# Graph layer with residual and layer norm on eight cores: the first eight blocks of the operands as single pieces, at most two of them in flight

## What was changed

Blocks 0 to 7 are now pieces of one block, and from the third on such a piece is issued only when the piece two before it has landed. Blocks 0 to 3 have x and adj apart in memory and in two transfers each, as block 0 had; ScalarE makes their x_hi, VectorE their adj_hi. Blocks 4 to 7 go in one transfer each and through the code of the pieces of two blocks (`hi` and `lo` made for the whole piece, TensorE waits for `lo`). The two positions counted in pieces move on by two, so that weight, bias and residual follow the same blocks as before. On the host the rows of blocks 0 to 3 are laid out anew.

```diff
--- before.py
+++ after.py
@@ -35,15 +35,17 @@
 DMA = 16
 
 
-SINGLES = 2 * KB
+OPENING = 2 * KB
+IN_FLIGHT = 2
+SINGLES = 4 * KB
 PIECES = [(b, b + 1) for b in range(SINGLES)] + [(b, b + KB) for b in range(SINGLES, BLOCKS, KB)]
 RAW_BLOCKS = 12
 PART_BLOCKS = 8
 END_PIECES = 2
 X, ADJ = 0, 1
 MAIN_PIECES = len(PIECES) - END_PIECES
-WEIGHT_AFTER = 10
-RESIDUAL_AFTER = 13
+WEIGHT_AFTER = 12
+RESIDUAL_AFTER = 15
 WARM_COLUMNS = 256
 WARM_UP = 28
 WARM_AFTER_X = 10
@@ -72,8 +74,8 @@
     identity = nc.dram_tensor("identity", [P, P], FP32, kind="ExternalInput").ap()
     out = nc.dram_tensor("out", [ROWS, FEATURES], FP32, kind="ExternalOutput").ap()
 
-    first_block = operands[0:P].rearrange("p (s j) -> (p s) j", s=2).rearrange("(s p) j -> s p j", s=2)
-    single_blocks = operands[P:SINGLES * P].rearrange("(k p) (s j) -> p k s j", p=P, s=2)
+    opening_blocks = operands[0:OPENING * P].rearrange("p (s j) -> (p s) j", s=2).rearrange("(k s p) j -> p k s j", s=2, p=P)
+    single_blocks = operands[OPENING * P:SINGLES * P].rearrange("(k p) (s j) -> p k s j", p=P, s=2)
     double_blocks = operands[SINGLES * P:].rearrange("(c p b) (s j) -> p c b s j", p=P, b=KB, s=2)
     weight_blocks = weight.rearrange("(k p) f -> p k f", p=P)
     x_tiles = x_rows.rearrange("(t p) f -> p t f", p=P)
@@ -116,7 +118,7 @@
         agg = ctx.enter_context(nc.psum_tensor("agg", [P, FBLOCKS, ROWS], FP32))
         acc = ctx.enter_context(nc.psum_tensor("acc", [P, TILES, FEATURES], FP32))
 
-        first_x_landed = sem("first_x_landed")
+        opening_x_landed = [sem(f"opening_x_landed{i}") for i in range(OPENING)]
         landed = [sem(f"landed{i}") for i in range(len(PIECES))]
         weight_landed = sem("weight_landed")
         bias_landed = sem("bias_landed")
@@ -131,7 +133,6 @@
         table_loaded = sem("table_loaded")
         x_hi_ready = sem("x_hi_ready")
         x_lo_ready = sem("x_lo_ready")
-        first_adj_hi_ready = sem("first_adj_hi_ready")
         adj_hi_ready = sem("adj_hi_ready")
         adj_lo_ready = sem("adj_lo_ready")
         hi_ready = sem("hi_ready")
@@ -172,15 +173,17 @@
                 if behind > RAW_BLOCKS:
 
                     before = piece_of(behind - 1 - RAW_BLOCKS)
-                    if before < SINGLES:
+                    if before < OPENING:
                         sp.wait_ge(adj_lo_ready, before + 1)
                     else:
-                        sp.wait_ge(lo_ready, before - SINGLES + 1)
-                if i == 0:
-                    sp.dma_start(raw[:, 0, X], first_block[X]).then_inc(first_x_landed, DMA)
-                    sp.dma_start(raw[:, 0, ADJ], first_block[ADJ]).then_inc(landed[0], DMA)
+                        sp.wait_ge(lo_ready, before - OPENING + 1)
+                if IN_FLIGHT <= i < SINGLES:
+                    sp.wait_ge(landed[i - IN_FLIGHT], DMA)
+                if i < OPENING:
+                    sp.dma_start(raw[:, i, X], opening_blocks[:, i, X]).then_inc(opening_x_landed[i], DMA)
+                    sp.dma_start(raw[:, i, ADJ], opening_blocks[:, i, ADJ]).then_inc(landed[i], DMA)
                 elif i < SINGLES:
-                    sp.dma_start(raw[:, i], single_blocks[:, i - 1]).then_inc(landed[i], DMA)
+                    sp.dma_start(raw[:, i], single_blocks[:, i - OPENING]).then_inc(landed[i], DMA)
                 else:
                     sp.dma_start(raw[:, ring((first, behind), RAW_BLOCKS)],
                                  double_blocks[:, i - SINGLES]).then_inc(landed[i], DMA)
@@ -216,11 +219,9 @@
 
             for i, piece in enumerate(PIECES):
                 source, part = ring(piece, RAW_BLOCKS), ring(piece, PART_BLOCKS)
-                if i < SINGLES:
-                    act.wait_ge(first_x_landed if i == 0 else landed[i], DMA)
+                if i < OPENING:
+                    act.wait_ge(opening_x_landed[i], DMA)
                     nc.scalar.activation(hi[:, i, X], raw[:, i, X], ACT.Copy).then_inc(x_hi_ready, 1)
-                    if i > 0:
-                        nc.scalar.activation(hi[:, i, ADJ], raw[:, i, ADJ], ACT.Copy).then_inc(adj_hi_ready, 1)
                 else:
                     act.wait_ge(landed[i], DMA)
                     if piece[1] > PART_BLOCKS:
@@ -265,23 +266,17 @@
 
             for i, piece in enumerate(PIECES):
                 source, part = ring(piece, RAW_BLOCKS), ring(piece, PART_BLOCKS)
-                if i < SINGLES:
-                    if i == 0:
-
-                        dve.wait_ge(landed[0], DMA)
-                        nc.vector.tensor_copy(hi[:, 0, ADJ], raw[:, 0, ADJ]).then_inc(first_adj_hi_ready, 1)
-
+                if i < OPENING:
+                    dve.wait_ge(landed[i], DMA)
+                    nc.vector.tensor_copy(hi[:, i, ADJ], raw[:, i, ADJ]).then_inc(adj_hi_ready, 1)
                     dve.wait_ge(x_hi_ready, i + 1)
                     nc.vector.tensor_tensor(lo[:, i, X], raw[:, i, X], hi[:, i, X].bitcast(FP32),
                                             ALU.subtract).then_inc(x_lo_ready, 1)
-                    if i == 0:
-                        dve.wait_ge(first_adj_hi_ready, 1)
-                    else:
-                        dve.wait_ge(adj_hi_ready, i)
+                    dve.wait_ge(adj_hi_ready, i + 1)
                     nc.vector.tensor_tensor(lo[:, i, ADJ], raw[:, i, ADJ], hi[:, i, ADJ].bitcast(FP32),
                                             ALU.subtract).then_inc(adj_lo_ready, 1)
                 else:
-                    dve.wait_ge(hi_ready, i - SINGLES + 1)
+                    dve.wait_ge(hi_ready, i - OPENING + 1)
                     nc.vector.tensor_tensor(lo[:, part], raw[:, source], hi[:, part].bitcast(FP32),
                                             ALU.subtract).then_inc(lo_ready, 1)
                 if i == WEIGHT_AFTER:
@@ -401,17 +396,14 @@
             pe.wait_ge(zeros_ready, 1)
             for _ in range(WARM_UP):
                 nc.tensor.matmul(acc[:, 0, 0:WARM_COLUMNS], zeros[:, 0:P], zeros[:], start=True, stop=True)
-            pe.wait_ge(first_x_landed, DMA)
+            pe.wait_ge(opening_x_landed[0], DMA)
             for _ in range(WARM_AFTER_X):
                 nc.tensor.matmul(acc[:, 0, 0:WARM_COLUMNS], zeros[:, 0:P], zeros[:], start=True, stop=True)
 
 
-            for i, (k, _) in enumerate(PIECES[:SINGLES]):
+            for i, (k, _) in enumerate(PIECES[:OPENING]):
                 pe.wait_ge(x_hi_ready, i + 1)
-                if i == 0:
-                    pe.wait_ge(first_adj_hi_ready, 1)
-                else:
-                    pe.wait_ge(adj_hi_ready, i)
+                pe.wait_ge(adj_hi_ready, i + 1)
                 for f in range(FBLOCKS):
                     nc.tensor.matmul(agg[:, f], hi[:, k, X, cuts[f]], hi[:, k, ADJ], start=k == 0, stop=False)
                 pe.wait_ge(x_lo_ready, i + 1)
@@ -422,9 +414,9 @@
                     last = nc.tensor.matmul(agg[:, f], hi[:, k, X, cuts[f]], lo[:, k, ADJ], start=False, stop=False)
                 last.then_inc(pieces_multiplied, 1)
 
-            for i, piece in enumerate(PIECES[SINGLES:MAIN_PIECES], SINGLES):
-
-                pe.wait_ge(lo_ready, i - SINGLES + 1)
+            for i, piece in enumerate(PIECES[OPENING:MAIN_PIECES], OPENING):
+
+                pe.wait_ge(lo_ready, i - OPENING + 1)
                 for f in range(FBLOCKS):
                     last = aggregate(f, piece)
                 last.then_inc(pieces_multiplied, 1)
@@ -459,8 +451,8 @@
 def laid_out(x, adj_rows):
 
     pairs = np.stack([x, adj_rows.T], axis=1)
-    first = pairs[:P].transpose(1, 0, 2).reshape(P, PAIR)
-    return np.ascontiguousarray(np.concatenate([first, pairs[P:].reshape(NODES - P, PAIR)]))
+    opening = pairs[:OPENING * P].reshape(OPENING, P, 2, FEATURES).transpose(0, 2, 1, 3).reshape(OPENING * P, PAIR)
+    return np.ascontiguousarray(np.concatenate([opening, pairs[OPENING * P:].reshape(NODES - OPENING * P, PAIR)]))
 
 
 def kernel(x, adj, L0_gnn_weight, L0_gnn_bias):
```

## What the kernel has to compute

```python
def reference(x, adj, weight, bias):          # x 4096x512, adj 4096x4096, weight 512x512
    support = x @ weight
    h = x + adj @ support + bias
    return layernorm(h, eps=1e-5)             # over the 512 features of a row, no gain or shift
```

## Where the time went without the edit

| | before |
|---|---|
| time, median of 3 runs | 114.68 us (114.63 to 114.85) |
| profiled execution, its own time | 114.97 us |
| span of its slowest core (of the eight: 111.8 to 113.4) | 113.4 us |
| TensorE (PE) busy | 104.9 us, 92% |
| VectorE (DVE) busy | 52.2 us, 46% |
| ScalarE (ACT) busy | 40.7 us, 36% |
| DMA in the first 60 us of the span | about full, 193 to 347 GB/s by stretch |
| mean granted TensorE clock of the eight cores | 0.987 to 0.998 |

### Its profile

The page is one execution under the profiler, slowest core; times in us unless marked ns, Lnnn a source line. Parts: engine busy times, 40 slices in busy tenths (PEclk is TensorE's granted clock), DMA queues, the critical chain, the costliest instruction groups (busy, mean ns, idle before and its releaser), DMA issues.

```text
span 113.4 us, 1325 instructions; the slowest of 8 cores (111.8 to 113.4 us)
## 1 busy us (share of the span) xinstructions
PE 104.9 (92%) x484; PEld 86.3 (76%) x484; DVE 52.2 (46%) x64; ACT 40.7 (36%) x38; POOL 6.1 (5%) x8
## 2 busy tenths in 40 slices
PE   4998997799999999999999999999999999999910
PEld 3786884688888888888888888888888888888900
DVE  0314906845860778038774352617000222267961
ACT  4205637356606480066824233342000222212360
POOL 0000000000000004950000000000000000000000
PEclk9999999999999999999999999999999999999995
DMA  0989999999999999999998300000000000000224
GB/s 35 248 228 325 316 292 335 335 352 259 376 335 296 291 326 301 312 338 358 324 338 298 159 9 0 6 0 3 0 0 0 0 0 0 0 6 0 92 92 185
DMA packets 4662, 20.33 MB, mean 179 GB/s; under 512 B 432, under 2 KB 560, under 8 KB 2864
## 3 DMA queue, kind: packets, MB, share of 16 engines
q1 hardware_dynamic: 4656, 20.25, 56.0%
HBM read 19.20 MB, written 1.05 MB: 179 GB/s over the span
## 4 chain that ended last, share of the span: by engine, by line
PE 77%; DMA 11%; DVE 4%; SPq 2%; ACT 2%; issue 1%; DVEq 0%; ACTq 0%
PE agg L389 23%; PE agg L390 23%; PE agg L391 23%; DMA raw<-operands 11%; PE acc L390 3%; PE acc L389 3%; PE acc L391 3%; DVE lo L285 2%; ACT hi L229 2%; SPq L183 1%; DVE normal L380 0%; SPq L181 0%; DVE std L338 0%; SPq L180 0%; DVE rstd L343 0%
## 5 line engine op out<-in xcount | busy, mean ns | idle before, releaser
L285 DVE TENSOR_TENSOR lo<-raw,hi 128x2048 fp32r<-128x2048 f32 x14 | 32.1, 2292 | 30.8 <-ACT hi L229 30.8
L389 PE MATMUL agg<-hi 128*128 128x512 f32 x112 | 43.7, 390 | 1.4 <-DVE lo L285 1.4
L391 PE MATMUL agg<-hi,lo 128*128 128x512 f32 x112 | 43.6, 389 | 0.0
L390 PE MATMUL agg<-lo,hi 128*128 128x512 f32 x112 | 43.6, 389 | 0.0
L229 ACT ACTIVATE hi<-raw 128x2048 fp32r<-128x2048 f32 x14 | 26.9, 1918 | 34.7 <-DMA raw<-operands 21.7
L389 PEld LDWEIGHTS agg<-hi 128*128 128x128 f32 x112 | 21.0, 188 | 6.2 <-issue 1.8
L391 PEld LDWEIGHTS agg<-hi,lo 128*128 128x128 f32 x112 | 21.0, 188 | 4.4
L390 PEld LDWEIGHTS agg<-lo,hi 128*128 128x128 f32 x112 | 21.0, 188 | 4.3
L297 DVE TENSOR_TENSOR agg_lo<-agg,agg_hi 128x512 fp32r<-128x512 f32 x4 | 2.8, 692 | 16.1 <-ACT agg_hi L244 16.1
L244 ACT ACTIVATE agg_hi<-agg 128x512 fp32r<-128x512 f32 x4 | 2.4, 597 | 18.1 <-PE agg L391 18.1
L209 POOL TENSOR_TENSOR residual<-residual,bias_all 128x512 f32<-128x512 f32 x4 | 5.9, 1506 | 43.3 <-DMA residual<-x_rows 43.3
(11 more groups left out here) (46 smaller groups left out, 52.2 us busy)
## 6 DMA issues: line engine op xcount, KB each, us to landing
raw<-operands SPq DMA_DIRECT2D x14, 1024.0 KB, 19.9
raw<-operands SPq DMA_DIRECT2D x3, 512.0 KB, 8.3
w_raw<-weight SPq DMA_DIRECT2D x1, 1024.0 KB, 19.8
residual<-x_rows SPq DMA_DIRECT2D x1, 1024.0 KB, 22.5
out<-normal SPq DMA_DIRECT2D x4, 256.0 KB, 2.0
raw<-operands SPq DMA_DIRECT2D x2, 256.0 KB, 2.9
bias_all<-bias SPq DMA_DIRECT2D x1, 256.0 KB, 19.3
eye_raw<-identity SPq DMA_DIRECT2D x1, 64.0 KB, 22.2
```

The lines of the kernel that those rows point to most:

```text
L285: nc.vector.tensor_tensor(lo[:, part], raw[:, source], hi[:, part].bitcast(FP32), ALU.subtract).then_inc(lo_ready, 1)
L389: nc.tensor.matmul(target, left_hi, right_hi, start=start, stop=False)
L390: nc.tensor.matmul(target, left_hi, right_lo, start=False, stop=False)
L391: return nc.tensor.matmul(target, left_lo, right_hi, start=False, stop=stop)
```

## A guess before measuring

TensorE was taken to bound the kernel, with time to win only before 20.50 us: holes of 0.50 + 1.58 = 2.08 us, 1.9 counted, so 114.7 - 1.9 = 112.8 us, range 112.2 to 113.9.

## Measured

New time over old: 1.0245, so slower.

The kernel with the change takes 117.78 us, median of 4 runs (116.89 to 118.15), against 114.77 us (median of 4 runs, 114.63 to 115.36) before: a ratio of 1.0245, 95% interval 1.0184 to 1.0307. By that ratio it is slower by about 2.8 us (3.0 by the two medians), where 1.9 us less were forecast.

A forecast was written before the change was run, and what follows sets the result against it.

The forecast's parts named there:

- a round of two blocks at 4 to 5 us: Loads of blocks 0 to 7: two blocks in flight land every 4 to 5 us, against 5.4 us of TensorE.
- its lead: Loads under the limit stay ahead of TensorE, since a round of 4 to 5 us is below its 5.4 us.
- The hole that stood behind block 3: TensorE's wait between block 3 and the first double piece, 18.02 to 20.50 us: 1.58 us to win back.
- The way to slower: Two in flight starve the queue: at 6 us a round the kernel takes 116.6 us; chance of slower 0.10.
- The two holes of the slowest core: TensorE's waits before block 1 (0.50 us) and behind block 3 (1.58 us): 2.08 us together, 1.9 counted.
- The hole at block 1: TensorE's wait between blocks 0 and 1, 9.27 to 10.67 us, ended by block 1's hi: 0.50 us to win.
- a landing near 6 us: With two blocks in flight block 1 lands near 6 us, well before TensorE wants it near 10.

## Looking back

### Why the prediction was wrong

**The main cause.** The kernel became slower because the limit of two pieces in flight starved the loads. With the change 178 to 219 GB/s were moved from 4 to 16 us, by core, against 267 to 293 before it. With the limit lifted, and every size, row and engine left as changed, it was 274 to 285 GB/s, no TensorE waited for operands, and the kernel took 113.94 us instead of 117.78; four in flight gave 113.76 us. TensorE paid for the low rate in a hole of up to 2.3 us in front of blocks 8 and 9, the first piece of two blocks, and on the two slowest cores again in a low clock behind it.

**The step that failed: a round of two blocks at 4 to 5 us.** The prediction estimated that two blocks in flight would land every 4 to 5 us, against 5.4 us that TensorE takes for two, so that its lead would hold. From the landing of block 0 to that of block 7, seven blocks, 16.4 to 20.4 us passed by core (read where the engines take the blocks up; on the slowest core 5.13 to 24.00), which is 4.7 to 5.8 us for two. The estimate took 2.9 us, the landing time of block 0's 256 KB transfers, and let it grow a little for 512 KB; measured in the limited stage were 4.5 us for 256 KB and 5.2 us for 512 KB. Without the limit the same seven blocks took 13.1 to 13.9 us, 3.8 to 4.0 us for two, although a single 512 KB transfer then took 10.0 us to land: a longer latency, but more under way. The landing time of a transfer alone was thus no measure of the stage's pace. Nor did the slow pace end with the limit: on the slowest core the last limited transfer, block 7, was issued at 17.74 us and taken up by ScalarE 6.3 us later, while the loads moved 167 GB/s from 18 to 22 us. Why the low rate goes on for 4 us is not shown; with four in flight or no limit it does not appear.

**What the lead was needed for.** Of the loads under the limit the prediction checked only that single blocks come as fast as TensorE eats them. The first piece of two blocks, blocks 8 and 9, needs more. On the slowest core it landed 3.86 us after block 7 (24.00 to 27.86) and took 4.46 us through ScalarE and VectorE, 8.3 us in all, while TensorE began block 7 about 27.3 us, 3.3 us after it had landed, and was done with it 2.7 us later. 8.3 - 3.3 - 2.7 is the hole, 2.3 us by the distance between starts (2.13 us of idle time by the profile). The hole that stood behind block 3 before the change, for the same reason, was mostly moved on by four blocks. The one core whose blocks came at 4.7 us for two had no hole at all, so the estimate's own range ended just where the loss began.

**The way to slower was named, but held for unlikely.** Starved loads with a round of 6 us were priced at 116.6 us with a chance of slower of 0.10. The mechanism came true at rounds of about 5.3 us (the median of the cores). The time was worse than its price because one term was missing: the clock.

**The term that was missing: TensorE's clock.** Behind a hole of 2.1 us two of the eight cores, the two slowest, showed matmuls 0.43 us apart instead of 0.227 and a mean granted clock of 0.72 from 30 to 36 us, that is the clock at its lower level of 1.2 GHz instead of 2.4 for about 3.5 us; eight matmuls took 3.48 us instead of 1.82. When 16 matmuls on zeros filled the hole, all cores kept the full clock, and the kernel took 115.88 us, though on the slowest core the real work started no earlier. So of the 2.8 us lost about 1.7 are the clock and 1.1 the net of old and new holes. Within the one profiled run the clock's part is 1.2 us: the slowest core that kept its clock spans 114.8 us, the slowest of all 116.0.

**The gain was over-sized as well.** The two holes of the slowest core were put at 2.08 us, of which 1.9 were counted. With the limit lifted no core had a hole, and the kernel gained 0.8%, 0.7 us by the medians and 0.9 by the ratio. The traces show why: TensorE starts block 0 at 6.9 to 8.5 us before the change, by core, and at 7.1 to 8.3 us without the limit. The holes of before fell on cores that had started early (start 7.34 us, hole 1.41 us behind block 3), while the core that started at 8.49 us had none. Without holes the latest starter sets the end: without the limit the core that started at 8.26 us has a span of 112.1 us, one that started at 7.14 us 111.0 us. These are the starts on TensorE and the spans of the core that started last before the change, and of these two:

```profile
8.49 1.19 PE L416 MATMUL agg<-hi 128*128 128x512 f32 x4
...
core 1: 112.8 us, clock 0.987
...
8.26 1.18 PE L408 MATMUL agg<-hi 128*128 128x512 f32 x4
...
core 2: 112.1 us, clock 0.988
...
7.14 1.18 PE L408 MATMUL agg<-hi 128*128 128x512 f32 x4
...
core 4: 111.0 us, clock 0.997
```

The traces of before already held this bound: the latest starter, which had no hole, spanned 112.8 us, only 0.6 us less than the slowest core's 113.4. A hole read on one core is a bound for that core, not for the slowest of eight.

**What was right.** The hole at block 1 did go, and nothing after the first 36 us mattered. But the limit was not what brought block 1 early: VectorE took up its adj at 7.9 to 9.0 us by core with it and at 7.8 to 9.0 us without it, where a landing near 6 us was forecast. The gain at block 1 does not need the limit, for the kernel without it has no hole there either; what is left for it are the two transfers and VectorE's copy beside ScalarE's. With blocks 1 to 3 in whole transfers under the same limit no core had a hole at block 1 either, so there VectorE's copy did without the two transfers; the copy alone, without the limit, was not measured. These whole transfers raised the rate only from 203 to 218 GB/s (means of the cores), and the same loads gave 203 in one run and 210 in another, so the transfers' shape was at most a minor part of the loss.

**Size of a transfer or bytes under way.** From 4 to 16 us transfers of 256 and 512 KB reached 274 to 285 GB/s with eight pieces let go at once, near the 267 to 293 GB/s of the kernel before with its larger pieces; with two in flight they did not. The Trainium skill, "DMA: Bandwidth & Descriptors", Rules for kernel authors, asks for at least 1 MiB in a DMA for maximum bandwidth. The traces do not contradict that: with pieces of 1 MB next in the queue the kernel without a limit moved 328 to 351 GB/s from 16 to 22 us. But what the change lost here came from the bytes under way, not from the size of one transfer.

### What to carry to other kernels

When transfers are throttled to make the first one land sooner, price the throttle by the stage's rate (bytes in flight over the time to land, on all cores at once), and compare its lead with the first large piece behind it, landing and preparation included; a limit of four cost nothing here where two cost 3.5% (117.78 against 113.76 us). A hole of TensorE can cost nearly twice its length when the clock falls behind it (2.13 us of idle time and 1.66 us of slow matmuls on the slowest core), so give every forecast hole of some 2 us that second price as a possible one. On several cores read the holes on each of them together with where each starts: only the core that starts last bounds what closing them can give.

### What the hardware showed unexpectedly

The clock's fall is not decided by the length of a hole alone: after the change cores 0 and 4 fell to the lower level behind holes of 2.14 and 2.13 us, while cores 2 and 6 kept the full clock behind 2.05 and 2.26 us, and before the change core 6 kept it behind 1.41 us. So the same kernel pays it on some cores in one run and on others in the next: by the mean clocks of the cores (0.978 to 0.983 on those that pay) it was cores 0 and 4, core 1, core 5, and cores 1, 3, 4 and 7 in the four runs after the change. With blocks 1 to 3 in whole transfers, holes of up to 1.6 us in the profiled run, some runs paid and some did not, and the times spread over 2.7 us (114.70 to 117.38, ten runs), where those of the kernel with four pieces in flight spread over 0.6 us (113.34 to 113.90, five runs).
